# Pair counts on VectorE, a bank of its own for the filler, and a new list of stages in an audio tower kernel

**Profile.** The page is one execution under the profiler, slowest core; times in us unless marked ns, Lnnn a source line. Parts: engine busy times, 40 slices in busy tenths (PEclk is TensorE's granted clock), DMA queues, the critical chain, the costliest instruction groups (busy, mean ns, idle before and its releaser), DMA issues.

```text
span 394.1 us, 11137 instructions
## 1 busy us (share of the span) xinstructions
PE 335.6 (85%) x3550; PEld 279.6 (71%) x3550; DVE 273.1 (69%) x846; ACT 210.3 (53%) x599; POOL 180.9 (46%) x205
## 2 busy tenths in 40 slices
PE   6579999996998997323899999999999999999980
PEld 2348687774886775211499999999988888888970
DVE  6864569988987876476378787887665656565650
ACT  2462767765869743300598788798433333333420
POOL 8820003107477786475777775000067275620230
PEclk9955566867769855555999999999999999999996
DMA  6413007062111111014244445222244444433300
GB/s 192 138 39 109 2 22 193 2 169 54 39 37 48 47 44 44 22 44 137 84 137 145 158 141 156 88 82 109 90 162 160 155 163 164 162 136 135 124 23 12
DMA packets 26563, 39.10 MB, mean 99 GB/s; under 512 B 7046, under 2 KB 12022, under 8 KB 26508
## 3 DMA queue, kind: packets, MB, share of 16 engines
q1 hardware_dynamic: 19660, 28.57, 21.8%
q0 software_dynamic: 6848, 9.81, 9.4%
HBM read 11.57 MB, written 6.41 MB: 46 GB/s over the span
## 4 chain that ended last, share of the span: by engine, by line
PE 66%; DVE 18%; ACT 6%; issue 5%; DVEq 1%; DMA 1%; POOLq 0%; SPq 0%; ACTq 0%
PE ps_qk L1511 4%; PE ps_tok L1511 4%; PE ps_qk L1512 3%; PE ps_tok L1512 3%; PE ps_sim L1531 3%; PE ps_sim L1530 3%; PE ps_qk L1513 3%; PE ps_sim L1532 3%; PE ps_tok L1513 3%; DVE wg_sb L1191 3%; PE ps_norm L1531 3%; PE ps_tok L1406 3%; PE ps_qk L1378 3%; PE ps_norm L1530 3%; PE ps_norm L1532 3%
## 5 line engine op out<-in xcount | busy, mean ns | idle before, releaser
L625 POOL DMA_INDIRECT out<-row x47 | 46.2, 984 | 96.2 <-DVE row L1221 55.4
L591 POOL DMA_INDIRECT rows<-row,pos x48 | 60.0, 1250 | 25.8 <-issue 15.7
L843 ACT ACTIVATE wqkv_sb<-ps_tok 128x512 f16<-128x512 f32 x60 | 35.6, 597 | 43.6 <-PE ps_tok L1513 43.5
L843 ACT ACTIVATE wqkv_sb<-ps_qk 128x512 f16<-128x512 f32 x61 | 36.2, 597 | 35.1 <-PE ps_qk L1513 34.4
L602 POOL DMA_INDIRECT row<-rows,gidx x47 | 44.8, 952 | 17.2 <-issue 13.6
L1191 DVE SCALAR_TENSOR_TENSOR wg_sb<-ps_tok,wqkv_sb 128x512 f16<-128x512 f32 x60 | 39.3, 688 | 16.5 <-ACT wqkv_sb L843 10.3
L1191 DVE SCALAR_TENSOR_TENSOR wg_sb<-ps_qk,wqkv_sb 128x512 f16<-128x512 f32 x61 | 40.0, 687 | 13.6 <-ACT wqkv_sb L843 6.7
L1530 PE MATMUL ps_norm<-w2h,wqkv_sb 128*128 x244 | 44.5, 219 | 0.7 <-DVE wg_sb L1191 0.7
L1532 PE MATMUL ps_norm<-w2h,wg_sb 128*128 x244 | 44.4, 219 | 0.0
L1531 PE MATMUL ps_norm<-w2l,wqkv_sb 128*128 x244 | 44.4, 219 | 0.0
L1531 PE MATMUL ps_sim<-w2l,wqkv_sb 128*128 x240 | 43.7, 219 | 0.0
(11 more groups left out here) (291 smaller groups left out, 918.9 us busy)
## 6 DMA issues: line engine op xcount, KB each, us to landing
wraw<-w1s SPq DMA_DIRECT2D x75, 256.0 KB
wraw<-in_L_ffn_W SPq DMA_DIRECT2D x8, 256.0 KB, 3.9
wraw<-in_L_ffn_W SPq DMA_DIRECT2D x4, 512.0 KB, 7.6
w1row<-in_L_ffn_W SPq DMA_DIRECT2D x4, 512.0 KB, 9.6
wqkv_sb<-in_L_attn_w_qkv SPq DMA_DIRECT2D x1, 768.0 KB, 5.3
rows<-row,pos POOLq DMA_INDIRECT x48, 3.4
row<-rows,gidx POOLq DMA_INDIRECT x47
out<-row POOLq DMA_INDIRECT x47
```

Of the source, the lines that this page charges most:

```text
L591: pool.indirect_dma_start(rows, bass.IndirectOffsetOnAxis(ap=pos[:, b, j:j + 1], axis=0), row[0:TOK, NT * b + j, :], None).then_inc(sent, 16)
L625: pool.indirect_dma_start(out_rows, bass.IndirectOffsetOnAxis(ap=row[0:n, t, DEST:DEST + 1].bitcast(U32), axis=0), row[0:n, t, 0:D], None, ...
L843: act.activation(hhi[:, u % 3, at], HPS[u % 2][:, at], ACT.Relu).then_inc(h_high, 1)
```

**Timings so far.**

| what | value |
|---|---|
| time, median of 3 | 396.02 us (393.74 to 401.97) |
| the profiled execution | 395.8 us, its span 394.1 us |
| busy over the span | PE 335.6, DVE 273.1, ACT 210.3, POOL 180.9 us |
| busy in 60 to 100 us | PE 35.44, DVE 35.35, ACT 26.96, POOL 13.05 us; PE clock 0.70 |
| busy in 100 to 140 us | PE 38.73, DVE 35.04, ACT 31.80, POOL 27.47 us; PE clock 0.80 |
| busy in 140 to 160 us | PE 17.01, DVE 12.41, ACT 6.99, POOL 14.33 us; PE clock 0.50 |
| busy in 160 to 175 us | PE 3.23, DVE 9.82, ACT 2.95, POOL 9.28 us; PE clock 0.50 |
| busy in 205 to 394 us | PE 171.59, DVE 122.66, ACT 98.70, POOL 75.62 us; PE clock 0.98 |
| line 1086, reduction of 125x168 on VectorE | 0.33 us |

**Task.**

```python
logits = xf @ Wr + br
probs = jax.nn.softmax(logits, axis=-1)
vals, idx = jax.lax.top_k(probs, K)          # K = 2 of E = 8 experts
cw = (jax.nn.one_hot(idx, E, dtype=x.dtype) * vals[..., None]).sum(axis=1)
def body(acc, params):
    W1e, b1e, W2e, b2e, cwe = params
    h = jax.nn.relu(xf @ W1e + b1e)
    y = h @ W2e + b2e
    return (acc + cwe[:, None] * y, None)
```

**Modification.** The pairs are counted on VectorE in `shares`: the mask is summed over the 6 blocks and added to a running sum per partition, `msum`, in bf16. `rank` adds that sum with one bf16 matmul by a matrix of ones, and the total counts come from `msum` after the last batch; the one-row counts in PSUM and their copy in `place` are gone. The second tokens of the last batch go to the banks `ps_qk` and no longer share `ps_tok2` with those of batch 6. The filler writes `ps_norm`, is 20 matmuls and not 24, and it and the first transposes stand ahead of the wait for the tables. The list of stages is another one (about half of it is cut here).

```diff
--- before.py
+++ after.py
@@ -74,9 +74,9 @@
 ROWF = DEST + 1
 GATHER0 = 8
 TABLE_CONSTS = 12 + 3 * (E - 1)
-WARM = 24
+WARM = 20
 CODE = 64
-CONSTS = 18
+CONSTS = 19
 WARM_SETUP = 8
 SLOTW = 4
 WCH = 1024
@@ -90,32 +90,32 @@
 
 
 ORDER = """
-smooth_a.0 tokens.0 copy_s.0 var.0 rho.0 kappa.0 gram.0 qk_high.0 shift_w.0 turn.0 qk_split.0 copy_gram.0
-high_w.0 gram_rest.0 gram_mid.0 smooth_b.0 tokens.1 copy_s.1 gram_low.0 qk.0 copy_turn.0 var.1 rho.1 kappa.1
...
-shares.3 square.4 norms.6 gram_mid.7 scatter.1 var2.4 copy_c.4 place.3 rho2.4 copy_u.5 sim.6 gram_low.7
-norm2.4 clamp.6 roots.6 top2.4 px.5 qk.7 scores.6 copy_px.5 exp_logits.4 copy_k.7 shares.4 exps.6 tokens2.5
-rank.4 square.5 prods.7 scatter.2 probs.6 copy_c.5 place.4 norms.7 scatter.3 union.6 shift_w.4 var2.5 rho2.5
-copy_u.6 clamp.7 sim.7 norm2.5 top2.5 px.6 roots.7 turn.7 exp_logits.5 scatter.4 copy_px.6 scores.7
-copy_turn.7 exps.7 shares.5 rank.5 tokens2.6 place.5 square.6 probs.7 var2.6 copy_c.6 low_w.4 union.7 rho2.6
-copy_u.7 px.7 norm2.6 top2.6 copy_px.7 exp_logits.6 rank.6 tokens2.7 square.7 shares.6 place.6 scatter.5
-var2.7 copy_c.7 rho2.7 norm2.7 top2.7 exp_logits.7 rank.7 scatter.6 shares.7 place.7 scatter.7
+smooth_a.0 tokens.0 copy_s.0 var.0 rho.0 qk_high.0 kappa.0 qk_split.0 gram.0 copy_gram.0 gram_rest.0
+gram_mid.0 gram_low.0 turn.0 shift_w.0 tokens.1 smooth_b.0 qk.0 high_w.0 copy_s.1 copy_turn.0 copy_k.0 var.1
...
+var.7 norm2.3 sim.5 copy_u.4 gram_low.6 roots.5 turn.6 px.4 qk.6 copy_px.4 copy_turn.6 top2.3 scores.5
+exp_logits.3 copy_k.6 prods.6 rho.7 rank.3 exps.5 kappa.7 probs.5 tokens2.4 place.3 gram.7 square.4 norms.6
+copy_gram.7 var2.4 copy_c.4 union.5 rho2.4 shares.3 gram_rest.7 gram_mid.7 norm2.4 copy_u.5 sim.6 px.5 clamp.6
+gram_low.7 roots.6 copy_px.5 top2.4 qk.7 high_w.4 rank.4 exp_logits.4 tokens2.5 copy_k.7 scores.6 scatter.2
+exps.6 prods.7 square.5 norms.7 shares.4 probs.6 union.6 sim.7 copy_c.5 var2.5 place.4 clamp.7 rho2.5 norm2.5
+copy_u.6 top2.5 roots.7 scores.7 px.6 copy_px.6 exp_logits.5 rank.5 shares.5 place.5 exps.7 probs.7 tokens2.6
+square.6 copy_c.6 var2.6 union.7 rho2.6 low_w.4 scatter.3 scatter.4 norm2.6 turn.7 top2.6 copy_u.7 px.7
+exp_logits.6 shares.6 copy_turn.7 copy_px.7 rank.6 tokens2.7 scatter.5 place.6 square.7 copy_c.7 var2.7 rho2.7
+scatter.6 norm2.7 top2.7 exp_logits.7 rank.7 shares.7 place.7 scatter.7
 """
 SCHEDULE = [(step.split(".")[0], int(step.split(".")[1])) for step in ORDER.split()]
 STAGES = list(dict.fromkeys(name for name, _ in SCHEDULE))
@@ -234,7 +234,8 @@
         chosen = sb("chosen", [TOK, 2, NT, E])
         exl = sb("exl", [TOK, 2, NT, E])
         mask = sb("mask", [TOK, 2, NT, NP], BF16)
-        counts = sb("counts", [1, B, NP])
+        msum = sb("msum", [TOK, B + 1, NP], BF16)
+        mrow = sb("mrow", [TOK, NP])
         sums = sb("sums", [TOK, 2, NT])
         rk = sb("rk", [TOK, NT, NP])
         posf = sb("posf", [TOK, NT])
@@ -307,7 +308,6 @@
         PX = ps_small[0:KA, 64:64 + NC2]
         RANK = ps_small[0:TOK, 208:208 + NT * NP].rearrange("p (j e) -> p j e", e=NP)
         COUNT = ps_small[:, 384:384 + NP]
-        RUNNING = ps_small[0:1, 416:416 + NP]
         BEFORE = ps_tok2[0:NB, 1, 256:257]
         UPTO = ps_tok2[0:1, 1, 272:272 + NB]
         UNITS = ps_tok2[0:1, 1, 0:2 * NNARROW].rearrange("p (k u) -> p k u", k=2)
@@ -319,7 +319,8 @@
                  ps_qk[:, 1, 0:NC2].rearrange("p (h n) -> p h n", n=NC2)]
         REST = [ps_tok2[:, 0, 0:3 * NC2].rearrange("p (h n) -> p h n", n=NC2),
                 ps_tok2[:, 1, 0:NC2].rearrange("p (h n) -> p h n", n=NC2)]
-        TOK2 = ps_tok2[0:TOK, :, 0:3 * NC2].rearrange("p a (j n) -> p a j n", n=NC2)
+        tok2 = [(ps_qk if b == B - 1 else ps_tok2)[0:TOK, :, 0:3 * NC2].rearrange("p a (j n) -> p a j n", n=NC2)
+                for b in range(B)]
 
 
         XPS = [bank[:, 0:WIDE].bitcast(F16) for bank in (ps_tok, ps_small)]
@@ -519,6 +520,7 @@
             const(pool.memset(SR[32:64, 3:5, :], 1.0))
             const(pool.memset(SR[32:64, 5:8, :], 1.0))
             const(pool.memset(onesb[:, :], 1.0))
+            const(pool.memset(msum[:, 0, :], 0.0))
             const(pool.memset(step_row[:, :], 1024.0))
             const(pool.affine_select(out=ident16[:, :], in_=ones16[:, :], compare_op=ALU.is_equal, fill=0.0,
                                base=0, pattern=[[-1, 128]], channel_multiplier=1))
@@ -784,14 +786,14 @@
                 if b >= 1:
                     act.wait_ge(done["norm2"], b)
                 for j in range(NT):
-                    last = act.activation(sq_sb[:, j, :], TOK2[:, j // 3, j % 3, 0:D], ACT.Square,
+                    last = act.activation(sq_sb[:, j, :], tok2[b][:, j // 3, j % 3, 0:D], ACT.Square,
                                           accum_out=rho2[:, 0, j:j + 1])
                 last.then_inc(done["square"], 1)
 
             def copy_c(b):
                 act.wait_ge(done["tokens2"], b + 1)
                 act.activation(row[0:TOK, NT * b:NT * b + NT, 0:D + 1].rearrange("p (a j) n -> p a j n", a=2),
-                               TOK2[:, :, :, 0:D + 1], ACT.Copy).then_inc(done["copy_c"], 1)
+                               tok2[b][:, :, :, 0:D + 1], ACT.Copy).then_inc(done["copy_c"], 1)
 
             def exp_logits(b):
                 act.wait_ge(lg_ready, b + 1)
@@ -1030,7 +1032,7 @@
                 dve.wait_ge(done["rho2"], b + 1)
                 polish(rho2[:, 2, :], rho2[:, 1, :], rho2[:, 0, :], rho[:, :, 0])
                 dve.wait_ge(done["copy_c"], b + 1)
-                dve.tensor_tensor(lg[:, b % 2].rearrange("p (a j) n -> p a j n", a=2), TOK2[:, :, :, D + 1:NC2],
+                dve.tensor_tensor(lg[:, b % 2].rearrange("p (a j) n -> p a j n", a=2), tok2[b][:, :, :, D + 1:NC2],
                                   rho.rearrange("p (a j) k -> p a j k", a=2).to_broadcast((TOK, 2, 3, E)),
                                   ALU.mult).then_inc(done["norm2"], 1)
 
@@ -1070,9 +1072,12 @@
 
                 dve.wait_ge(done["exp_logits"], b + 1)
                 step(dve, dve.tensor_reduce(sums[:, 0, :], exl[:, b % 2], AX, ALU.add))
+                dve.wait_ge(done["top2"], b + 1)
+                dve.tensor_reduce(mrow[:, :], mask[:, b % 2].rearrange("p j e -> p e j"), AX, ALU.add)
                 dve.wait_ge(chosen_ready, b + 1)
                 dve.tensor_tensor(chosen[:, b % 2], chosen[:, b % 2], exl[:, b % 2], ALU.mult)
                 step(dve, dve.reciprocal(sums[:, 1, :], sums[:, 0, :]))
+                dve.tensor_tensor(msum[:, b + 1, :], mrow[:, :], msum[:, b, :], ALU.add).then_inc(counted, 1)
                 dve.scalar_tensor_tensor(row[0:TOK, NT * b:NT * b + NT, CW:CW + E], chosen[:, b % 2], 1.0 / (WS * WS),
                                          sums[:, 1, :].rearrange("p (j k) -> p j k", k=1).to_broadcast((TOK, NT, E)),
                                          ALU.mult, ALU.mult).then_inc(done["shares"], 1)
@@ -1080,7 +1085,6 @@
             def place(b):
 
                 dve.wait_ge(done["rank"], b + 1)
-                dve.tensor_copy(counts[:, b, :], RUNNING).then_inc(counted, 1)
                 dve.tensor_tensor(rk[:, :, :], RANK, mask[:, b % 2], ALU.mult).then_inc(rank_read, 1)
                 dve.wait_ge(rank_read, b + 1)
                 step(dve, dve.tensor_reduce(posf[:, :], rk[:, :, :], AX, ALU.add))
@@ -1398,12 +1402,15 @@
             def tokens2(b):
                 pe.wait_ge(done["copy_px"], b + 1)
                 pe.wait_ge(done["copy_turn"], emitted_before("tokens2", b, "turn"))
-                if b >= 1:
+                if b == B - 1:
+                    pe.wait_ge(done["copy_u"], B)
+                    pe.wait_ge(done["prods"], 2 * B)
+                elif b >= 1:
                     pe.wait_ge(done["norm2"], b)
                     pe.wait_ge(done["square"], b)
                     pe.wait_ge(done["copy_c"], b)
                 for j in range(NT):
-                    last = pe.matmul(TOK2[:, j // 3, j % 3, :], lhsT=SR[:, b, TOK * j:TOK * j + TOK], rhs=R[:, b % 2, :],
+                    last = pe.matmul(tok2[b][:, j // 3, j % 3, :], lhsT=SR[:, b, TOK * j:TOK * j + TOK], rhs=R[:, b % 2, :],
                                      start=True, stop=True)
                 last.then_inc(done["tokens2"], 1)
 
@@ -1414,21 +1421,16 @@
                 bank_small("rank", b)
                 if b == 0:
                     pe.wait_ge(table_consts, TABLE_CONSTS)
-                for j in range(NT):
-                    pe.matmul(RUNNING, lhsT=onesb[0:TOK, 0:1], rhs=mask[:, b % 2, j, :], start=(j == 0),
-                              stop=(b == 0 and j == NT - 1))
-                if b:
-                    pe.matmul(RUNNING, lhsT=ones[0:1, 0:1], rhs=counts[:, b - 1, :], start=False, stop=True)
                 pe.matmul(RANK, lhsT=tri[0:TOK, 0:TOK], rhs=mask[:, b % 2], start=True, stop=False)
-                if b:
-                    pe.matmul(RANK, lhsT=ones[0:1, 0:TOK],
```

(39 more changed lines are left out.)

**Effect.** Change in run time: -1.1%.

| | before | after |
|---|---|---|
| median, 20 runs each | 396.89 us (392.01 to 402.70) | 392.71 us (388.88 to 398.30) |
| ratio | | 0.9889, 95% interval 0.9852 to 0.9927 |
| span of the profiled execution | 394.1 us | 387.4 us |
| its last places written | 170.17 us | 164.04 us |
| its first gather | 184.55 us | 179.93 us |

The change saves 4.2 us by the medians, 1.1%. By the means of all runs it is 4.1 us (95% interval, runs redrawn, 2.4 to 5.9 us). The profiled executions differ by more, 6.7 us: that of after took 389.09 us against a median of 392.71 us, so its trace has to be read with care. Nothing is won in the units; all of it stands before the first of them.

A forecast was written before the change was run, and what follows sets the result against it. Until about 140 us TensorE and VectorE, both nearly full, were taken to bound the kernel, then one latency chain of the last batches. Savings of 2 + 2.5 + 1.8 = 6.3 us gave 389.5 us, between 382 and 397.

The forecast's parts named there:

- The filler: Tile stage: filler in its own bank starts about 1.2 us earlier, four matmuls shorter; first transposes at about 190.0 us, saving 1.8 us.
- The tail: Last batches, ranks of batches 5, 6 and 7: each 1.0 us less, partly hidden by GpSimd's scatters; 2 us taken.
- The stretch before 140 us: Early batches: TensorE relieved by 5 us, VectorE charged for each batch; with the new list 2.5 us gained.
- The price on VectorE: Before 140 us, VectorE 88% busy: about 0.35 us more for each batch, a reduction and small add for a copy.
- The way to a slower kernel: New list delays places, TensorE idles at 1.2 GHz; a batch 1.5 us late ends near 406 us; slower given 0.09.

**Why the prediction held in its range, and where its sum was off.**

**Main cause.** The 4.2 us are two parts: shorter ranks in the last batches, about 2.5 to 3 us, and the filler, about 1.8 us in the traces. The rank is the stage on TensorE that numbers the tokens of a pair, and the second tokens of the next batch stand right behind it on TensorE. Without the one-row matmuls and the fp32 matmul of the running count it is 1.3 us shorter at 1.2 GHz, and the next batch comes that much earlier; behind the last rank the places follow. The kernel before, then the one with the counts' move alone (TensorE from the rank of batch 6 on, which starts at 154.13 us in the kernel before, and the places of batch 7 on VectorE):

```profile
156.70 3.10 PE L1406 MATMUL ps_tok<-R,SR 97*125 97x137 f32 x12
166.21 0.31 PE L1418 MATMUL ps_small<-mask,onesb 125*1 125x28 bf16 x6 [6.40 <-DVE mask L1060]
169.69 0.48 DVE L1087 CAST pos<-posf 125x6 uint32<-125x6 f32 x1
```

```profile
152.95 0.37 PE L1421 MATMUL ps_small<-mask,tri 125*125 125x168 bf16 x1 [0.57 <-ACT R L782]
154.23 3.02 PE L1410 MATMUL ps_tok<-R,SR 97*125 97x137 f32 x12
163.66 0.40 PE L1421 MATMUL ps_small<-mask,tri 125*125 125x168 bf16 x1 [6.41 <-DVE mask L1062]
165.94 0.61 DVE L1091 CAST pos<-posf 125x6 uint32<-125x6 f32 x1
```

The rank of batch 6 holds TensorE for 2.57 us in the first and 1.28 us in the second. From its start to the last places it is 16.0 us in both kernels with the counts on TensorE that ran this stretch at 1.2 GHz, and 13.3 to 13.6 us in the three with them on VectorE that did. With the counts' move alone the kernel took 393.62 us instead of 396.62 us, and by the means 2.5 us less (0.8 to 4.2 us).

The other part is the filler: the first unit followed its input after 3.12 us before and after 1.15 us in the whole change (1.35 us where the filler alone was changed), and from the first unit on nothing differed by more than about half a us. By time alone the filler's part isn't resolved (396.0 us against 397.6 us); the trace shows it. The new list and the bank of the second tokens brought nothing that can be measured: with the old list the kernel took 392.82 us, with the old bank 393.55 us, with everything 392.71 us.

Two paths lead from the last batches to the first unit. One goes from the last places over the tables, some 13 to 15 us on VectorE, to the filler and the first transposes; the other over the scatters and gathers to the input of these transposes. Before, the first was the longer by 2 us (192 against 189.83 us), so the shorter ranks counted there in full. With the new filler the two end within 0.6 us of each other. On the second the ranks count only as far as GpSimd waits for places: those of batch 7 lay ready 0.90 us before their scatter in the kernel before, and 1.83 us, 1.83 us, 1.84 us and 3.31 us in the four with the counts on VectorE.

**The filler was to bring 1.8 us.** Right: 1.8 to 2.0 us at the first unit. The mechanism was right too: the old filler stood behind the tables and held transposes whose input was ready.

**The tail was to bring 2 us, from three ranks 1.0 us shorter and part of it hidden behind scatters.** The mechanism was right and the size somewhat low. All three ranks count, and each gives 1.2 to 1.4 us where the clock is the same. For batch 5: from the start of its rank to the mask of batch 6 it is 12.2 to 12.3 us in the two kernels with the counts on TensorE that ran at 1.2 GHz, and 10.8 to 11.1 us in the three with them on VectorE. For batch 7, from the mask to the reading of the rank: 2.83 us and 1.61 us. Part of it is hidden, as foreseen. The first gather comes 1.8 us earlier after the mask of batch 6, and 0.5 us of that is one scatter that took 2.5 us in three kernels with the counts on TensorE and 2.07 us in the four with them on VectorE, which was not foreseen; so that this sum comes near 2 us is partly luck. By the times the counts' move brought 2.5 to 3 us.

**The stretch before 140 us was to bring 2.5 us.** This is the step that failed: it brought nothing. The mask of batch 5 came at 139.46 to 143.05 us with the counts on VectorE and at 140.64 to 141.14 us with them on TensorE. With one list of stages, that of before, the rank of batch 5 started at 141.80 us with the counts on TensorE and at 141.83 us with them on VectorE. TensorE was relieved as foreseen, by 8.0 us over the kernel. The price on VectorE was foreseen as well: the reduction over the blocks takes 0.44 us and the addition 0.19 us, but the next instruction starts 0.35 us and 0.11 us after them, and the copy that fell away had held it for 0.10 us, so a batch costs about 0.36 us, where 0.35 us had been put, on an engine that was 88% busy. What was wrong is that the relief of TensorE would come through beside this price. That TensorE's time in that stretch counts is shown by the kernel with four more fp32 matmuls for each rank: 7.7 us of them moved the mask of batch 5 by 11.2 us. So work added to one of two nearly full engines cost its whole length and more, and work taken from it and put on the other gained nothing. That VectorE's share ate the gain is argued from this; no run left the reduction out, and the cause stays open. Leaving this term at zero, the forecast's sum would have been 3.8 us instead of 6.3 us, against 4.2 us measured.

**The way to a slower kernel, by a new list that delays the places,** didn't come: the new list and the new filler with the old counts took 394.97 us against 397.6 us.

**What to carry to other kernels.**

When work moves between two engines that are both nearly full, don't count on a gain there: here there was none. Look for it in the stretch where the batches run as one latency chain. There a stage can count with its whole length in every batch, not only for its own result but for what stands behind it on its engine: follow the engine's order from the stage to the next batch. Then look where the next path begins to decide. Here it is GpSimd, which no longer waits for places in the whole change, so shorter ranks would bring little more on that path. Filler matmuls belong ahead of every wait that their successor doesn't need, so that they end before the successor's input is ready; whether their own bank or their smaller number matters by itself was not tried.

**What the runs showed of the hardware.**

The clock granted to TensorE differed between executions in which the batches' code is the same. The kernel before and the one with the filler alone run the same instructions until the tile stage. One stretch of each, by windows (us, busy time of PE, PEld, DVE, ACT, POOL, then the clock, the DMA share and GB/s), the kernel before first:

```profile
140.00:150.00 10.00, 9.30 (x46) 7.24 (x44) 6.75 (x30) 5.32 (x24) 7.87 (x8) 0.50 0.19 47
```

and the one with the filler alone:

```profile
140.00:150.00 10.00, 7.61 (x52) 5.57 (x51) 8.22 (x34) 6.68 (x30) 8.17 (x7) 0.84 0.19 47
```

That is 1.2 GHz throughout against 2.4 GHz for most of the time, and the second is 1.5 us ahead at the mask of batch 7 (166.15 and 164.67 us). In the trace of after the second tokens of batch 7 fell into a stretch at 2.4 GHz and took 1.60 us:

```profile
153.54 1.60 PE L1413 MATMUL ps_qk<-R,SR 97*125 97x137 f32 x12
```

They took 3.10 us (156.70 to 159.80 us) before and 3.02 us with the counts alone. So about 1.4 us of this trace's lead is clock and not code, which goes some way to explain why the profiled pair differs by 6.7 us and the medians by 4.2 us. The Trainium skill, "TensorE: Matmul & The Clock Gate", section "What's actually happening", says that the number of slow matmuls at a start varies from run to run of one kernel. These traces agree: the same 24 filler matmuls took 7.09 us in the kernel before and 8.12 us in the one with the counts' move alone.

GpSimd paused after the third scatter of batch 6 in every trace: 4.31 to 4.37 us from start to start instead of 1.49 us (158.52 to 162.87 us in after, 161.67 to 165.99 us before). What it waited for, the profile doesn't show ("issue"). It is a good part of why the last places wait for their scatter.
